# The second bias of group 0: from four TensorE products and a VectorE addition to the DRAM scratch and a GpSimd addition

## The chip, the cores and the metric

The kernel runs on one core of a Trainium2 chip. The metric is the device time of one execution in microseconds, the median over runs. Times inside an execution come from one profiled execution, counted from the start of its span. PE is TensorE, DVE is VectorE, ACT is ScalarE, POOL is GpSimd, SP is SyncE, whose queue issues most DMAs.

## What is computed

`x` holds 64 graphs of 128 nodes with 128 features. The reference adds to `x` one masked graph attention of its layer norm, then adds a mixture of experts:

```
x = x + gnn(layernorm(x), adj)
xl = layernorm(x)
logits = mean(xl over nodes) @ Wr + br               # one routing per graph
top 2 of 8 experts per graph, weights w[k]
y[e] = gelu(xl @ W1[e] + b1[e]) @ W2[e] + b2[e]
x = x + layernorm(sum_k w[k] * y[top[k]] + xl) * gamma + beta
```

All in float32. The sum over the two chosen experts of `w[k] * b2[e]` is one row of 128 numbers per graph; this text calls it the second bias. It is the same for all 128 nodes of the graph.

## The kernel before

The 64 graphs are worked in 16 groups of G = 4. A first phase (to about 128 us) does the attention and leaves, for each group, `xl_res` (the layer norm), `xlT_res` (its transpose) and `x_res`. A short routing phase follows, with many small dependent steps between PE, DVE and ACT, and then the experts phase, from about 134 us to the end. Every engine has its own program, and the order on each engine is written out by hand; semaphores join them.

The experts phase, per graph b = 4g + j:

- **Picks.** The two chosen experts' W1 (with b1 columns) are copied from `w1_sb` to `w1_pick[:, j]`. For j = 1 and 2 DVE copies them (`pick`, line 993). For j = 0 and 3 SP issues two DMAs (`pick` on SP, line 321), counted by the semaphores `w1_moved[0]` and `w1_moved[1]`. In group 0 DVE copies j = 0, 1, 3 and SP moves j = 2.
- **hidden(g, j)** (PE, line 1316): four float32 products, recorded as eight instructions, into one of the banks q, k, p, y. It waits for the pick and for the gelu of the graph four earlier.
- **gelu** (ACT, line 710): four activations into `hT`.
- **experts(b)** (PE, line 1327): four products into one of the banks v, w, s, t, two graphs behind hidden: PE alternates hidden(g, j) and experts(4g + j - 2).
- **z** (DVE, line 1045): `xl_res += w[k] * y[k]` for k = 0, 1, straight from the bank. The first z of a group waits until the second bias has been added to `xl_res` (semaphore `res_ready`, for group 0 `first_res_ready`). Behind z come `bn_stats` (line 1050) and, at the next group's first graph, `bn_aggr` (line 1055).
- **root, scale, shift, add** (POOL, lines 479 to 487, 462, 466, 470): the second layer norm's root, gamma, beta (added ahead to `x_res`, line 466), and the sum. ACT applies the root (`unit`, line 718). SP stores the group.

The second bias, before the change. Once the weights are known, PE computes it for all 64 graphs in one product (`dense_bias`, line 1286, bank_t); DVE copies it to `bias2` (line 1024); SP writes it to the DRAM scratch `bias2_dram` (line 362), waits until that has landed, and then loads it back one group at a time, broadcast to all 128 partitions (`load_bias2`, line 328, 256 KB into `b2bc`), group 1 on the semaphore `bias2_in[1]`, group 2 on `bias2_in[0]`, and so on by turns. POOL adds it to `xl_res` (line 498). Group 0 doesn't wait for that: behind the product of `dense_bias` PE computes its bias rows already broadcast, one product per graph into bank_s (line 1289), and DVE adds the bank to `xl_res` (line 1027).

On SP's queue the order around the change is: two picks of group 0, the places tables, pick(1, 0) (two DMAs), the scratch write, the wait for its landing, load_bias2(1), and then `group_step` for g = 1, 2, ...: pick(g, 0) (not for g = 1), load_bias2(g + 1), the store of group g - 5, pick(g, 3). In each step load_bias2 waits for the load two before it on the same semaphore: on line 344, `16 * (i + c // 2)`, with i = 0 and c = g in the steps that are written out (g = 1 to 5); a value of 0 means no wait.

On POOL the order is, for each g: the bias addition for g (not for 0), root(g - 2), the shifts (two at g = 0, three at g = 1, then one), scale and add for g - 3.

Of the kernel before, what the change touches and what calls it, by code (L numbers as in the profile page):

```python
# [22 lines left out]
ALU = mybir.AluOpType  # L23
# [3 lines left out]
P = 128  # L27
G = 4
# [11 lines left out]
def wait(engine, semaphore, value):  # L40

    if not isinstance(value, int) or value > 0:
        engine.wait_ge(semaphore, value)
# [9 lines left out]
def run_steps(engine, body, first, loop_from, loop_to, end):  # L53


    for s in range(first, loop_from):
        body(0, s)
    with engine.Fori(loop_from // 2, loop_to // 2) as i:
        body(i, 0)
        body(i, 1)  # L60
    for s in range(loop_to, end):
        body(0, s)


def build(nc, x, adj, Wv, bv, Wk, bk, Wq, bq, Wo, bo, Wr, br, W1, b1, W2, b2, gamma, beta, out):
    GRAPHS, NODES, D = x.shape
    E, _, FF = W1.shape
# [7 lines left out]
    def live(g):  # L75
        return not isinstance(g, int) or 0 <= g < GROUPS
# [16 lines left out]
    with ctx:  # L93
# [6 lines left out]
        def sem(name):  # L100
            return ctx.enter_context(nc.semaphore(name))
# [3 lines left out]
        xl_res = sb("xl_res", [P, GRAPHS * D])  # L105
        xlT_res = sb("xlT_res", [P, GRAPHS * P])
        b2bc = sb("b2bc", [P, GRAPHS * D])
# [9 lines left out]
        b2_sb = sb("b2_sb", [E, D])  # L117
# [22 lines left out]
        stats = sb("stats", [P, 2, 2 * G, 6])  # L140
        mv = sb("mv", [P, 2, 2 * G, 2])
# [24 lines left out]
        denseT = sb("denseT", [E, GRAPHS])  # L166
# [10 lines left out]
        b_p, b_t, b_s, b_y, b_q, b_k, b_v, b_w = (bank("bank_" + n) for n in "ptsyqkvw")  # L177
# [40 lines left out]
        bias2_in = [sem(f"bias2_in{n}") for n in range(2)]  # L218
# [1 line left out]
        w1_picked = sem("w1_picked")  # L220
        w1_moved = [sem(f"w1_moved{j}") for j in range(2)]
        h_in_psum, gelu_done, e_in_psum = sem("h_in_psum"), sem("gelu_done"), sem("e_in_psum")
        res_ready, first_res_in_psum, first_res_ready = (
            sem("group_res_ready"), sem("first_res_in_psum"), sem("first_res_ready"))
        z0_done, z_done, zstats_done = sem("z0_done"), sem("z_done"), sem("zstats_done")
        ln2_chain, ln2_ready, unit_ready = (
            sem("ln2_chain"), sem("group_ln2_ready"), sem("group_unit_ready"))
# [11 lines left out]
        def group(tensor, g):  # L239

            return tensor[:, bass.ds(g * GD, GD)]

        def graph(tensor, b):

            return tensor[:, bass.ds(b * D, D)]
# [34 lines left out]
        def _(sp):  # L280
# [46 lines left out]
            def load_bias2(g, n):  # L327
                sp.dma_start(group(b2bc, g), bias2_v[bass.ds(g, 1), :]
                             .broadcast_to([P, GD])).then_inc(bias2_in[n], 16)
# [9 lines left out]
            def group_step(i, c):  # L339
                g = 2 * i + c  # L340
                if live(g) and not (isinstance(g, int) and g == 1):
                    pick(g, 0)
                if live(g + 1):
                    wait(sp, bias2_in[(c + 1) % 2], 16 * (i + c // 2))
                    after(sp, bias2_in[(c + 1) % 2], i, 16)
                    load_bias2(g + 1, (c + 1) % 2)
                if live(g - STORE_LAG):
                    store(g - STORE_LAG)
                if live(g):
                    pick(g, G - 1)  # L350

            at = row_places(mybir.EngineType.SP, w1_row, 2, W1C)
# [9 lines left out]
            sp.dma_start(bias2_dram, bias2[:, :]).then_inc(bias2_out, 16)  # L362
            sp.wait_ge(bias2_out, 16)
            load_bias2(1, 1)
            run_steps(sp, group_step, 1, 6, GROUPS - 2, GROUPS - 3 + STORE_LAG)
            for n in range(2):
                sp.wait_ge(half_final_ready, n + 1)
# [8 lines left out]
        def _(pool):  # L376
# [115 lines left out]
            def group_step(i, c):  # L492

                g = 2 * i + c
                if live(g) and not (isinstance(g, int) and g == 0):
                    wait(pool, bias2_in[c % 2], 16 * (i + (c + 1) // 2))
                    after(pool, bias2_in[c % 2], i, 16)
                    nc.gpsimd.tensor_tensor(group(xl_res, g), group(xl_res, g), group(b2bc, g),  # L498
                                            ALU.add).then_inc(res_ready, 1)
                if live(g - 2):  # L500
                    root(g - 2, c % 2)
                for n in SHIFT_ORDER.get(g, (g,)):
                    shift(n)
                if live(g - 3):
                    wait(pool, unit_ready, g - 2)
                    after(pool, unit_ready, g)
                    scale(g - 3)
                    wait(pool, scaled, g - 2)
                    wait(pool, shifted, min(g + 1, GROUPS))
                    add(g - 3)  # L510
# [241 lines left out]
        def _(dve):  # L752
# [212 lines left out]
            vec = nc.vector  # L965
# [48 lines left out]
            for k in range(TOP):  # L1014
# [8 lines left out]
            dve.wait_ge(route_pe, 5)  # L1023
            vec.tensor_copy(bias2[:, :], b_t[0:GRAPHS, TOP * GRAPHS:TOP * GRAPHS + D]
                            ).then_inc(bias2_ready, 1)
            dve.wait_ge(first_res_in_psum, 1)
            vec.tensor_tensor(group(xl_res, 0), group(xl_res, 0), b_s[:, :], ALU.add
                              ).then_inc(first_res_ready, 1)
            dve.wait_ge(experts_ready, 3)


            def z_of(g, j, k):
                b = g * G + j
                by = y_banks[j]
                at = k * D
                if k == 0:
                    dve.wait_ge(e_in_psum, b + 1)
                    if j == 0:
                        if isinstance(g, int) and g == 0:
                            dve.wait_ge(first_res_ready, 1)  # L1040
                        else:
                            dve.wait_ge(res_ready, g)
                else:
                    dve.wait_ge(z0_done, b + 1)
                vec.scalar_tensor_tensor(graph(xl_res, b), by[:, at:at + D],  # L1045
                                         w_bc[:, k, bass.ds(b, 1)], graph(xl_res, b),
                                         ALU.mult, ALU.add).then_inc((z0_done, z_done)[k], 1)

            def z_stats(b, j):
                vec.bn_stats(stats[:, 0, j, :], graph(xl_res, b)).then_inc(zstats_done, 1)  # L1050

            def aggregate(g, par):
                wait(dve, ln2_ready, g - 1)
                for j in range(G):
                    op = vec.bn_aggr(mv[:, par, j, :], stats[:, 0, j, :])
                op.then_inc(ln2_aggr, 1)

            def group_step(i, c, chain, picks):

                g = 2 * i + c  # L1060
                if picks:
                    at = pick_places((g + 1) * G + 1, G - 2)
                if chain:
                    dve.wait_ge(zstats_done, g * G)
                for j in range(G):
                    if picks and 0 < j < G - 1:
                        pick(g + 1, j, at[TOP * (j - 1):])
                    z_of(g, j, 0)
                    if chain and j == 0:
                        aggregate(g - 1, (c + 1) % 2)  # L1070
                    if j > 0:
                        dve.wait_ge(z_done, g * G + j)
                        z_stats(g * G + j - 1, j - 1)
                    z_of(g, j, 1)
                dve.wait_ge(z_done, g * G + G)
                z_stats(g * G + G - 1, G - 1)

            dve.wait_ge(w1_at_ready, 16)
            group_step(0, 0, False, True)
            for g in range(1, GROUPS - 1):  # L1080
                group_step(0, g, True, True)
            g = GROUPS - 1
            dve.wait_ge(zstats_done, g * G)
            aggregate(g - 1, 0)
# [18 lines left out]
            for j in range(G):  # L1103
                dve.wait_ge(last_centred, j + 1)
                op = vec.scalar_tensor_tensor(graph(x_res, g * G + j), b_k[:, j * D:(j + 1) * D],
                                              rstd[:, 1, j:j + 1], graph(x_res, g * G + j),
                                              ALU.mult, ALU.add)
# [5 lines left out]
        def _(pe):  # L1113
# [170 lines left out]
            def dense_bias():  # L1284
                pe.wait_ge(route_dve, 19)
                nc.tensor.matmul(b_t[0:GRAPHS, TOP * GRAPHS:TOP * GRAPHS + D], denseT[:, :],
                                 b2_sb[:, :], start=True, stop=True).then_inc(route_pe, 1)
                for j in range(G):
                    op = nc.tensor.matmul(b_s[:, j * D:(j + 1) * D],
                                          denseT[:, j:j + 1].broadcast_to([E, P]), b2_sb[:, :],  # L1290
                                          start=True, stop=True)
                op.then_inc(first_res_in_psum, 1)


            pe.wait_ge(w2_in, 16)
# [39 lines left out]
            def group_step(g):  # L1335
                at = places(mybir.EngineType.PE, w2_at, g * G - LAG, G, FC * D)
                for j in range(G):
                    hidden(g, j)
                    if isinstance(g, int) and j == 0:
                        pe.wait_ge(first_res_ready, 1)  # L1340
                    if isinstance(g, int) and j == 1:
                        pe.wait_ge(bias2_ready, 1)
                    experts(g * G + j - LAG, (j - LAG) % G, at[TOP * j:TOP * j + TOP])
# [40 lines left out]
```

## Time and profile before

| | us |
|---|---|
| median of 3 runs (range) | 262.15 (261.92 to 263.98) |
| the profiled execution, its own time | 262.51 |
| its span, first to last instruction | 260.4 |
| PE busy | 244.1 |
| ACT busy | 202.6 |
| POOL busy | 197.2 |
| DVE busy | 190.1 |

The span is what the trace shows; the execution's own time is some 2 us longer, for what lies around it. The execution shown took 0.36 us more than the median. Matmuls are pipelined and their ends are modelled, so neighbouring PE rows overlap by some 0.1 us; the distance between starts is the pace.

### The profile page before, as it was taken

How to read it: one execution, taken by the hardware profiler on the slowest of the kernel's cores; microseconds unless marked ns; L12 is line 12 of the kernel's file. 1: busy time of each engine (PE TensorE's matmuls, PEld its weight loads, DVE VectorE, ACT ScalarE, POOL GpSimd, SP SyncE). 2: the span in 40 equal slices, each digit the busy share in tenths (PEclk: the TensorE clock that was granted, in tenths of full speed). 3: DMA queues.
4: the chain of work that ended last, by engine and by line, in shares of the span. 5: the costliest groups of instructions: out<-in, count | busy, mean ns of one | idle time of the engine just before them, and what ended most of it. 6: DMA issues, size and time to landing. Idle time of an engine off the chain costs nothing.

```text
span 260.4 us, 6940 instructions
## 1 busy us (share of the span) xinstructions
PE 244.1 (94%) x1778; PEld 210.5 (81%) x1779; DVE 190.1 (73%) x807; ACT 202.6 (78%) x660; POOL 197.2 (76%) x295
## 2 busy tenths in 40 slices
PE   8799999999999999997699799999999999999990
PEld 5377666767776777786698798999999999999990
DVE  3766888999999999997554686566665656656665
ACT  2458888989999999988556467888888888888980
POOL 4556377878886887865403499999999999997795
PEclk9799999999999999999979999999999999999996
DMA  6999965000000000000011442354455444544333
GB/s 191 266 290 288 291 220 145 4 0 1 3 1 3 0 1 3 3 0 3 1 42 48 166 138 90 98 160 142 141 162 160 125 154 129 161 142 142 122 102 101
DMA packets 39263, 27.59 MB, mean 106 GB/s; under 512 B 2619, under 2 KB 36758, under 8 KB 39238
## 3 DMA queue, kind: packets, MB, share of 16 engines
q1 hardware_dynamic: 38560, 26.86, 35.1%
q10 hardware_dynamic: 582, 0.27, 0.4%
q0 software_dynamic: 96, 0.20, 0.3%
q8 instruction: 8, 0.13, 0.2%
q14 instruction: 17, 0.14, 0.2%
HBM read 14.90 MB, written 4.23 MB: 73 GB/s over the span
## 4 chain that ended last, share of the span: by engine, by line
PE 54%; POOL 22%; issue 9%; ACT 5%; DVE 4%; DMA 4%; SPq 1%; DVEq 0%; POOLq 0%; ACTq 0%
POOL xl_res L393 11%; PE bank_q L1316 5%; PE bank_k L1316 5%; PE bank_y L1316 5%; PE bank_t L1327 4%; PE bank_p L1316 4%; PE bank_s L1327 4%; POOL score L407 4%; PE bank_v L1327 4%; PE bank_w L1327 4%; PE bank_v L1178 2%; POOL neg_mask L422 2%; PE bank_k L1178 2%; PE bank_q L1178 2%; PE bank_w L1138 2%
## 5 line engine op out<-in xcount | busy, mean ns | idle before, releaser
L393 POOL TENSOR_SCALAR xl_res<-x_res,neg_mean,rstd 128x128 f32<-128x128 f32 x114 | 53.3, 482 | 21.1 <-DVE rstd L793 20.1
L1128 PEld LDWEIGHTS bank_t<-ident,xl_res 128*128 128x128 f32 x116 | 14.2, 141 | 17.3 <-issue 10.4
L466 POOL TENSOR_TENSOR x_res<-x_res,beta_bc 128x512 f32<-128x512 f32 x16 | 20.3, 1275 | 9.2 <-DVE w_bc L1019 9.2
L718 ACT ACTIVATE xl_res<-xl_res,neg_mr,rstd (+1 forms) x60 | 26.8, 513 | 0.0
L710 ACT ACTIVATE hT<-bank_p,w_pick 128x128 f32<-128x128 f32 x64 | 18.3, 373 | 9.1 <-PE bank_p L1316 9.1
L562 ACT ACTIVATE prob<-score,neg_max 128x128 f32<-128x128 f32 x64 | 24.9, 405 | 0.5 <-DVE neg_max L806 0.4
L710 ACT ACTIVATE hT<-bank_k,w_pick 128x128 f32<-128x128 f32 x64 | 18.3, 370 | 8.9 <-PE bank_k L1316 8.9
L407 POOL TENSOR_TENSOR score<-score,neg_mask 128x512 f32<-128x512 f32 x15 | 19.0, 1269 | 7.2 <-DVE score L823 7.2
L498 POOL TENSOR_TENSOR xl_res<-xl_res,b2bc 128x512 f32<-128x512 f32 x15 | 19.1, 1274 | 5.9 <-DMA b2bc<-bias_scratch 5.9
L1045 DVE SCALAR_TENSOR_TENSOR xl_res<-bank_v,w_bc,xl_res 128x128 f32<-128x128 f32 x32 | 10.8, 337 | 15.5 <-PE bank_v L1327 13.1
L993 DVE COPY w_pick<-w_sb 128x258 f32 x66 | 20.0, 345 | 1.8 <-DVE w_row L982 1.0
L710 ACT ACTIVATE hT<-bank_q,w_pick 128x128 f32<-128x128 f32 x64 | 18.3, 374 | 3.7 <-PE bank_q L1316 3.6
L1045 DVE SCALAR_TENSOR_TENSOR xl_res<-bank_t,w_bc,xl_res 128x128 f32<-128x128 f32 x32 | 11.0, 343 | 13.5 <-PE bank_t L1327 13.3
L710 ACT ACTIVATE hT<-bank_y,w_pick 128x128 f32<-128x128 f32 x64 | 18.4, 388 | 2.9 <-PE bank_y L1316 2.9
L1050 DVE BATCH_NORM_STATS2 stats<-xl_res 128x6 f32<-128x128 f32 x64 | 18.3, 286 | 0.6
L1128 PE MATMUL bank_t<-ident,xl_res 128*128 128x128 f32 x116 | 17.6, 274 | 1.1 <-POOL xl_res L393 1.1
L571 ACT ACTIVATE rel<-bank_y,rden 128x128 f32<-128x128 f32 x56 | 16.0, 368 | 3.2 <-PE bank_y L1138 3.2
L1316 PE MATMUL bank_y<-xlT_res,w_pick 128*128 (+1 forms) x128 | 17.0, 276 | 1.4 <-DMA w_pick<-w_sb 1.4
L1178 PE MATMUL bank_q<-xlT_res,wq_sb 128*128 128x512 f32 x32 | 16.8, 606 | 1.2 <-ACT xlT_res L602 1.2
L1316 PE MATMUL bank_q<-xlT_res,w_pick 128*128 (+1 forms) x128 | 17.3, 278 | 0.5 <-ACT hT L710 0.5
L470 POOL TENSOR_TENSOR x_res<-x_res,xl_res 128x512 f32<-128x512 f32 x13 | 16.5, 1269 | 1.0
L1178 PE MATMUL bank_k<-xlT_res,wk_sb 128*128 128x512 f32 x32 | 17.2, 622 | 0.0
(177 smaller groups left out, 733.9 us busy)
## 6 DMA issues: line engine op xcount, KB each, us to landing
w_pick<-w_sb SPq DMA_DIRECT2D x62, 129.0 KB, 2.0
x_res<-in_x SPq DMA_DIRECT2D x16, 256.0 KB, 5.4
b2bc<-in_adj SPq DMA_DIRECT2D x16, 256.0 KB, 5.4
b2bc<-bias_scratch SPq DMA_DIRECT2D x15, 256.0 KB, 3.4
out<-x_res SPq DMA_DIRECT2D x13, 256.0 KB, 3.4
w_sb<-in_L_ffn_W SPq DMA_DIRECT2D x1, 1024.0 KB, 7.1
out<-x_res SPq DMA_DIRECT2D x4, 128.0 KB, 1.9
out<-x_res ACTq DMA_DIRECT2D x2, 128.0 KB, 1.9
```

The costliest lines, as they stand in the source:

```text
L393: op = nc.gpsimd.tensor_scalar(graph(xl_res, g * G + j), graph(x_res, g * G + j), neg_mean[:, par, n:n + 1], rstd[:, par, n:n + 1], ALU.ad ...
L407: nc.gpsimd.tensor_tensor(score[:, g % 2, :], score[:, g % 2, :], neg_mask[:, :], ALU.add).then_inc(score_ready, 1)
L466: nc.gpsimd.tensor_tensor(by_graph(group(x_res, g)), by_graph(group(x_res, g)), repeat(beta_bc[:, :], G), ALU.add).then_inc(shifted, 1)
L562: last = nc.scalar.activation(prob[:, j * P:(j + 1) * P], score[:, par, j * P:(j + 1) * P], ACT.Exp, bias=neg_max[:, par, j:j + 1], accum_ ...
L710: last = nc.scalar.activation(hT[:, j, at:at + P], h_banks[j][:, at:at + P], ACT.Gelu, bias=w1_pick[:, j, k, FF + f:FF + f + 1])
L718: last = nc.scalar.activation(graph(xl_res, g * G + j), graph(xl_res, g * G + j), ACT.Identity, scale=rstd[:, at, j:j + 1], bias=neg_mr[:, ...
L993: vec.tensor_copy(w1_pick[:, j, k, :], w1_sb[:, bass.ds(at[k], W1C)]).then_inc(w1_picked, 1)
L1045: vec.scalar_tensor_tensor(graph(xl_res, b), by[:, at:at + D], w_bc[:, k, bass.ds(b, 1)], graph(xl_res, b), ALU.mult, ALU.add).then_inc((z ...
L1128: op = nc.tensor.transpose(dst[:, j * P:(j + 1) * P], src[:, j * P:(j + 1) * P], ident[:, :])
L1178: nc.tensor.matmul(dst[:, :], w[:, :], group(xlT_res, s), start=True, stop=True).then_inc(done, 1)
L1316: op = nc.tensor.matmul(h_banks[j][:, at:at + P], w1_pick[:, j, k, f * P:(f + 1) * P], graph(xlT_res, b), start=True, stop=True)
L1327: op = nc.tensor.matmul(y_banks[j][:, k * D:(k + 1) * D], hT[:, j, (k * FC + f) * P:(k * FC + f + 1) * P], w2_sb[:, bass.ds(at[k] + f * D, ...
```

## The change

Group 0 takes its second bias like the other groups. PE's four products and DVE's addition go. SP issues load_bias2(0) behind load_bias2(1), on `bias2_in[0]`, and the waits of SP and POOL on the `bias2_in` semaphores count that load too. POOL adds it at g = 1, behind the addition for group 1, once DVE has made all of group 0's z (the sum is the same in either order), and then signals `first_res_ready`. DVE's z of group 0 no longer wait for the bias. The statistics of group 0 move: DVE takes its four `bn_stats` and its aggregation in one piece, in a `stats` half of their own, in its step for g = 1 ahead of the copies for j = 2.

```diff
@@ SP, group_step @@
                 if live(g + 1):
-                    wait(sp, bias2_in[(c + 1) % 2], 16 * (i + c // 2))
+                    wait(sp, bias2_in[(c + 1) % 2], 16 * (i + (c + 1) // 2))
                     after(sp, bias2_in[(c + 1) % 2], i, 16)
                     load_bias2(g + 1, (c + 1) % 2)
...
             sp.wait_ge(bias2_out, 16)
             load_bias2(1, 1)
+            load_bias2(0, 0)
             run_steps(sp, group_step, 1, 6, GROUPS - 2, GROUPS - 3 + STORE_LAG)
@@ POOL, group_step @@
                 if live(g) and not (isinstance(g, int) and g == 0):
-                    wait(pool, bias2_in[c % 2], 16 * (i + (c + 1) // 2))
+                    wait(pool, bias2_in[c % 2], 16 * (i + c // 2 + 1))
                     after(pool, bias2_in[c % 2], i, 16)
                     nc.gpsimd.tensor_tensor(group(xl_res, g), group(xl_res, g), group(b2bc, g),
                                             ALU.add).then_inc(res_ready, 1)
+                if g == 1:
+                    pool.wait_ge(bias2_in[0], 16)
+                    pool.wait_ge(z_done, G)
+                    nc.gpsimd.tensor_tensor(group(xl_res, 0), group(xl_res, 0), group(b2bc, 0),
+                                            ALU.add).then_inc(first_res_ready, 1)
@@ DVE, end of the routing @@
-            dve.wait_ge(first_res_in_psum, 1)
-            vec.tensor_tensor(group(xl_res, 0), group(xl_res, 0), b_s[:, :], ALU.add
-                              ).then_inc(first_res_ready, 1)
@@ DVE, z_of @@
                     if j == 0:
-                        if isinstance(g, int) and g == 0:
-                            dve.wait_ge(first_res_ready, 1)
-                        else:
-                            dve.wait_ge(res_ready, g)
+                        wait(dve, res_ready, g)
@@ DVE, statistics @@
+            def first_group_stats():
+                dve.wait_ge(first_res_ready, 1)
+                for j in range(G):
+                    z_stats(j, j, 1)
+                dve.wait_ge(zstats_done, G + 1)
+                aggregate(0, 0, 1)
@@ DVE, group_step @@
                 for j in range(G):
+                    if g == 1 and j == 2:
+                        first_group_stats()
                     if picks and 0 < j < G - 1:
                         pick(g + 1, j, at[TOP * (j - 1):])
                     z_of(g, j, 0)
                     if chain and j == 0:
                         aggregate(g - 1, (c + 1) % 2)
-                    if j > 0:
+                    if j > 0 and g > 0:
                         dve.wait_ge(z_done, g * G + j)
                         z_stats(g * G + j - 1, j - 1)
                     z_of(g, j, 1)
...
             for g in range(1, GROUPS - 1):
-                group_step(0, g, True, True)
+                group_step(0, g, g > 1, True)
@@ PE, dense_bias @@
                 nc.tensor.matmul(b_t[0:GRAPHS, TOP * GRAPHS:TOP * GRAPHS + D], denseT[:, :],
                                  b2_sb[:, :], start=True, stop=True).then_inc(route_pe, 1)
-                for j in range(G):
-                    op = nc.tensor.matmul(b_s[:, j * D:(j + 1) * D],
-                                          denseT[:, j:j + 1].broadcast_to([E, P]), b2_sb[:, :],
-                                          start=True, stop=True)
-                op.then_inc(first_res_in_psum, 1)
@@ PE, group_step @@
                     hidden(g, j)
-                    if isinstance(g, int) and j == 0:
-                        pe.wait_ge(first_res_ready, 1)
```

## Rows read from the trace of the kernel before

**Rows 1.** The page: the last chain's shares of the span, by engine.

```profile
PE 54%; POOL 22%; issue 9%; ACT 5%; DVE 4%; DMA 4%; SPq 1%; DVEq 0%; POOLq 0%; ACTq 0%
```

**Rows 2.** That chain in order of time, 139 to 150 us, and late: start, us, what.

```profile
139.27 0.37 PE bank_t L1286 x2
...
139.98 3.81 DMA bias_scratch<-bias
...
143.80 0.36 SPq L328
...
144.21 0.44 SPq L328
...
145.92 2.60 DMA w_pick<-w_sb
...
148.56 1.16 PE bank_y L1316 x8
...
240.19 0.91 PE bank_t L1327 x8
```

**Rows 3.** PE's timeline, 139 to 155 us: start, us, line, operation, count [idle before].

```profile
139.56 1.15 PE L1289 MATMUL bank_s<-b_sb,denseT 8*128 8x128 f32 x8
140.65 1.16 PE L1327 MATMUL bank_w<-w_sb,hT 128*128 x8
...
148.56 1.16 PE L1316 MATMUL bank_y<-xlT_res,w_pick 128*128 128x128 f32 x8 [1.40 <-DMA w_pick<-w_sb]
149.56 1.06 PE L1327 MATMUL bank_w<-w_sb,hT 128*128 x8
...
154.04 1.06 PE L1316 MATMUL bank_p<-xlT_res,w_pick 128*128 x8
```

**Rows 4.** SP's queue, 147.4 to 148.2 us: both issues of pick(2, 0).

```profile
147.18 1.13 SPq L321 DMA_DIRECT2D w_pick<-w_sb  x2
```

**Rows 5.** DMA issues: load(1); loads (1) and (2); a pick at 137.5. Last: us to landing.

```profile
b2bc<-bias_scratch SPq DMA_DIRECT2D x1, 256.0 KB, 3.1
...
b2bc<-bias_scratch SPq DMA_DIRECT2D x2, 256.0 KB, 3.4
...
w_pick<-w_sb SPq DMA_DIRECT2D x1, 129.0 KB, 2.0
```

**Rows 6.** Stretches: us, busy of PE, PEld, DVE, ACT, POOL; granted clock; DMA share; GB/s.

```profile
128.50:129.00 0.50, 0.00 (x0) 0.00 (x0) 0.28 (x2) 0.15 (x1) 0.50 (x2) 1.00 0.00 0
...
129.50:130.00 0.50, 0.45 (x3) 0.43 (x4) 0.22 (x1) 0.00 (x0) 0.00 (x0) 0.50 0.00 0
...
132.50:133.00 0.50, 0.50 (x3) 0.41 (x2) 0.21 (x2) 0.00 (x0) 0.00 (x0) 0.61 0.00 0
...
147.00:148.00 1.00, 0.16 (x2) 0.00 (x0) 0.00 (x0) 0.45 (x2) 0.98 (x1) 1.00 0.67 227
```

**Rows 7.** DVE's timeline, 140 to 153 us.

```profile
140.75 0.69 DVE L1027 TENSOR_TENSOR xl_res<-xl_res,bank_s 128x512 f32<-128x512 f32 x1 [0.80 <-PE bank_s L1289]
...
142.58 0.49 DVE L993 COPY w_pick<-w_sb 128x258 f32 x2
...
146.25 0.29 DVE L1050 BATCH_NORM_STATS2 stats<-xl_res 128x6 f32<-128x128 f32 x1
148.41 0.35 DVE L1045 SCALAR_TENSOR_TENSOR xl_res<-bank_v,w_bc,xl_res 128x128 f32<-128x128 f32 x1 [1.87 <-POOL xl_res L498]
148.68 0.37 DVE L1055 BATCH_NORM_AGGREGATE mv<-stats 128x2 f32<-128x6 f32 x4
...
151.57 1.93 DVE L993 COPY w_pick<-w_sb 128x258 f32 x2
```

**Rows 8.** POOL's timeline, 147 to 152 us, and its first idle time after that.

```profile
147.02 1.26 POOL L498 TENSOR_TENSOR xl_res<-xl_res,b2bc 128x512 f32<-128x512 f32 x1 [5.90 <-DMA b2bc<-bias_scratch]
148.24 3.83 POOL L466 TENSOR_TENSOR x_res<-x_res,beta_bc 128x512 f32<-128x512 f32 x3
...
237.05 0.19 POOL L479 TENSOR_SCALAR ln_var<-mv 128x4 f32<-128x4 f32 x1 [1.42 <-DVE mv L1055]
```

More of the change, by code:

```diff
@@ L222, in build @@
         h_in_psum, gelu_done, e_in_psum = sem("h_in_psum"), sem("gelu_done"), sem("e_in_psum")
-        res_ready, first_res_in_psum, first_res_ready = (
-            sem("group_res_ready"), sem("first_res_in_psum"), sem("first_res_ready"))
+        res_ready, first_res_ready = sem("group_res_ready"), sem("first_res_ready")
         z0_done, z_done, zstats_done = sem("z0_done"), sem("z_done"), sem("zstats_done")
@@ L1047, in z_of, with z_stats, aggregate @@
                                          ALU.mult, ALU.add).then_inc((z0_done, z_done)[k], 1)
-            def z_stats(b, j):
-                vec.bn_stats(stats[:, 0, j, :], graph(xl_res, b)).then_inc(zstats_done, 1)
-            def aggregate(g, par):
+            def z_stats(b, j, at=0):
+                vec.bn_stats(stats[:, at, j, :], graph(xl_res, b)).then_inc(zstats_done, 1)
+            def aggregate(g, par, at=0):
                 wait(dve, ln2_ready, g - 1)
                 for j in range(G):
-                    op = vec.bn_aggr(mv[:, par, j, :], stats[:, 0, j, :])
+                    op = vec.bn_aggr(mv[:, par, j, :], stats[:, at, j, :])
                 op.then_inc(ln2_aggr, 1)
+            def first_group_stats():
[4 more added lines that the diff above has]
+                aggregate(0, 0, 1)
             def group_step(i, c, chain, picks):
@@ L1074, in group_step @@
                     z_of(g, j, 1)
-                dve.wait_ge(z_done, g * G + G)
-                z_stats(g * G + G - 1, G - 1)
+                if g > 0:
+                    dve.wait_ge(z_done, g * G + G)
+                    z_stats(g * G + G - 1, G - 1)
             dve.wait_ge(w1_at_ready, 16)
```

## The prediction

> **What bounds the kernel now.** I read the page first: the chain that ended last runs 54% over TensorE (PE) and 22% over GpSimd (POOL) [rows 1]. Then I read that chain in order of time around the change, since a share over the whole span says nothing of one microsecond in it, and then each engine's timeline there. Until 139.6 us it runs through PE. Then it leaves PE: DMA of the second bias to the DRAM scratch (139.98, 3.81 us), two issues on SP's queue at line 328 (143.80 and 144.21: load_bias2 of groups 1 and 2), the second half of the pick DMA for group 1, graph 3 (issued 145.92, landed 2.60 us later), and PE again at 148.56 [rows 2]. So between 140 and 148.5 PE's own work sets nothing: PE finished the experts of graph 4 at about 147.15, and stood 1.40 us until that pick landed [rows 3]. From 148.56 PE is the chain again, eight products per block and 0.89 us per block, to about 241 us [rows 2], and what follows there on DVE and POOL starts from PE's last blocks. A microsecond lost by PE after 148.56 is a microsecond of the whole; one won by PE before 147 is not.
>
> **What is removed.** (1) Four float32 products at line 1289, recorded as eight instructions, 1.15 us on the timeline and 1.09 from their start at 139.56 to the next block at 140.65 [rows 3]. All PE work behind them to the end of graph 4 comes 1.09 us earlier, so PE stands at hidden(1,3) from 146.06. That pays only if the pick there comes earlier, and none of the steps in its chain [rows 2] starts earlier: the bias product in bank_t is issued ahead of the removed four, so the scratch write still starts at 139.98. The 1.09 us turn into wait: 0. (2) DVE's addition at line 1027, 0.69 us after 0.80 us of idling, also 0: DVE still idles 1.87 us later, for POOL's addition to group 1 [rows 7]. (3) PE's wait on first_res_ready, 0: no idle time stands in front of its bank_s block.
>
> **What SP's queue gets.** After the scratch has landed SP issues load(1), then the new load(0), then enters its steps with g = 1. There load(2) used to have no wait, the value being 16*(0 + 1//2) = 0. Now it is 16*(0 + 2//2) = 16 on bias2_in[0]: SP waits until load(0) has landed. Behind that wait, in program order, stand load(2), both halves of pick(1,3), both of pick(2,0), load(3) and everything later. Later values of the wait are met by the same loads as before.
>
> The new load(0) is issued where load(2) was, at 144.21. Its landing is bounded by rows: load(1) alone took 3.1 us, and the median of the two together is 3.4, so the second took 3.7 [rows 5]; load(0) is now the second of the pair, but without the pick that followed at 145.27. I take the middle, 3.4, and keep 3.1 to 3.7. It lands at 147.61, and with 0.04 us to wake up, load(2) goes out at 147.65, which is 3.44 us later than before. The second half of pick(1,3) goes out 1.71 us behind load(2) (145.92 - 144.21 [rows 2]), at 149.36. It took 2.60 us behind 512 KB of bias loads; a pick with nothing around it takes 2.0 [rows 5]. With one load in front I take 2.3: landed at 151.66, PE restarts at 151.7 in place of 148.56. **Plus 3.1 us**; from the ends (3.1 and 2.0; 3.7 and 2.6) plus 2.5 to 3.7.
>
> The Trainium skill, "DMA: Bandwidth & Descriptors", section "Anatomy of one DMA", gives a DMA some 2.0 us fixed and its bytes at 436 GB/s; an estimate from it for 256 KB is 2.6 us, and by that the sum would be 0.8 us smaller. No load of this trace [rows 5] came in under 3.1, so the rows decide.
>
> pick(2,0), the next in the queue, was issued second at about 147.80 [rows 4]; at 151.24 it lands at 153.3. PE wants it 1.9 us of blocks plus its restart after 151.7, at 153.6: 0, with 0.3 us to spare.
>
> **What the longer stand does to PE's clock.** PE now stands from 146.06 to 151.7, 5.6 us. Before, the 1.40 us stand went by with a granted clock of 1.00. But at 128.5 to 129.5 PE stood idle between two tiny routing products, and from 129.5 the granted clock was 0.50 (1.2 in place of 2.4 GHz) until 132.9, with PE busy throughout [rows 6]. The nearest row for a stand of 5.6 us is the one after which the clock fell. A half-rate stretch of 3.4 us with PE on the path loses 1.7. If part of it falls into the stand that part is free; if it lasts twice as long it loses 3.4. Bounds 0 and 3.4, and I take **plus 1.7**.
>
> The Trainium skill, "TensorE: Matmul & The Clock Gate", section "HAM oscillation", describes just this pattern, a DMA wait between groups of matmuls after which the next group starts at half rate; by it the sum is 4.8, and by the row of the 1.40 us stand alone it would be 3.1.
>
> **What POOL and DVE get.** POOL adds group 0 right after group 1 (147.02 + 1.26 [rows 8]): one more addition of the same 128x512 shape, 1.27 us, to 149.55, load(0) and the four z's of group 0 being done by then. Its three shifts (3.83 us [rows 8]) end at 153.4, load(2) has landed at about 151, and addition 2 ends 1.3 us later than before, against z(2,0), which comes with PE some 3 us or more later: 0. POOL's later work without a pause ends at 235.6, where it idled 1.42 us for DVE [rows 8]; 1.27 more fits even if PE did not move.
>
> DVE loses the four bn_stats and the aggregation of group 0 at their old places and gets them in one piece at g = 1, j = 2, ahead of the copies pick(2,2). z(1,1) follows experts(5), which now end 3.1 us later; before, it was done when the copies of pick(2,2) began at 151.57, so now at 154.7. Then come four bn_stats (0.29 us the last of a group, less where they overlap) and four bn_aggr in 0.37, about 1.4 us, to 156.1. The two copies took 1.93 us beside POOL's additions and shifts, and 0.49 at 142.58 where POOL was idle [rows 7]; POOL is then waiting for this very aggregation, so 156.6. PE wants pick(2,2) at 154.04 + 3.1 = 157.1 [rows 3] at full clock, later at half: 0, and 0.9 us late if the copies were slow again. ScalarE wants the root of group 0, four small POOL instructions behind that aggregation, only after gelu(2,2), over 2 us after 157.1: 0.
>
> **Sum.** 3.1 + 1.7 = 4.8 us. The profiled execution took 262.51 us with a span of 260.4, the median of the runs is 262.15; the same 4.8 on the median gives **267.0 us**, 1.8% slower. Own range: +2.5 + 0 to +3.7 + 3.4, cut at both ends, 264.7 to 269.2.
>
> **Rivals.**
> - The clock holds through the stand: +3.1, 265.3 us. For it: the 1.40 us stand that cost nothing. Against: four times the length, and the fall at 129.5.
> - The clock stays down for a second stretch: +3.1 + 3.4, 268.7 us. For it: PE's work restarts late in a stretch in which it mostly stood. Against: the fall at 129.5 ended after about 3.4 us [rows 6].
> - DVE becomes late: the clock holds and pick(2,2) comes 0.7 to 0.9 us after PE wants it: +3.9, 266.0 us. Needs POOL's additions beside the copies, which the order of POOL's queue speaks against.
> - SP passes its new wait at once, so that only one more issue of 0.44 us [rows 2] lies ahead of pick(1,3): 262.6 us. Against: nothing else adds to bias2_in[0] before.
> - **Not slower**: PE's restart at 148.56 was not for the pick but for POOL's addition to group 1, which ended at 148.28, DVE taking it up at 148.41 [rows 7]; both stand within 0.3 us of PE's restart. Then the restart stays where it is, SP's new wait delays only DMAs that have slack, and the time is 262.15, or 261.1 if the removed 1.09 us came through too. It decides only if the pick landed well before 148.5. Against: hidden() at line 1316 waits for w1_moved and for gelu of the graph four earlier, never for the residual, and the pick's landing, 148.52, is 0.04 before the restart.
>
> **Numbers.** Forecast 0.70, clock holds 0.12, second stretch 0.08, DVE late 0.04, wait passed at once 0.03, not slower 0.03. The range 264.7 to 269.2 takes in the first four but for the lower tail of the clock case and the far end of the second. A measurement of this kernel can tell about 1%, 2.6 us, from no change: slower by over that (above 264.8) 0.91, within it 0.08 (the last two and a piece of the clock case), faster 0.01, since no step here can win more than the 1.09 us.
>
> **What would show it.** In the changed profile: scratch write still at 140; load(1) and load(0) back to back at 143.8 and 144.2; SP's queue idle some 3 us for a bias load; load(2) at 147.6; the pick at 149.4; PE idle 5 to 6 us ahead of its bank_y block at 151.7; a granted clock of 0.50 within the blocks after it; POOL with two additions back to back at 147 to 149.6 and no long wait after; from some 160 us the same 0.89 us per block. Wrong would be: a restart of PE before 150, a clock of 1.00 throughout, or a second stand of PE before 165.

## The result and the profile after

The changed kernel takes 267.23 us (median of 4 runs, 264.09 to 267.49), the kernel before 263.06 beside it (4 runs); the ratio is 1.0183, 95% interval 1.013 to 1.0237: slower, clear of noise. Medians are over all runs and ratios over those in the faster of two states alone, so a ratio need not be the quotient of two medians (here 1.016). The profiled execution took 267.21 us with a span of 265.4, 5.0 us over the span before. 267.0 was forecast, 4.8 us over a median of 262.15. The ratio gives 4.8 us too; by the medians beside each other it is 4.2, as a fourth run of the kernel before, 264.83 us, moved its median up by 0.9. That the two totals agree to 0.2 us is therefore in part luck.

The chain of the changed kernel in order of time, 140 to 159 us (start us, us, what); it answers to [rows 2]:

```profile
139.89 0.29 DVE bias L1029
...
140.20 3.07 DMA bias_scratch<-bias
...
143.28 0.36 SPq L327
...
143.69 3.54 DMA b2bc<-bias_scratch
...
147.24 0.34 SPq L327
...
148.85 2.41 DMA w_pick<-w_sb
...
151.30 2.08 PE bank_y L1320 x8
153.38 1.71 PE bank_w L1331 x8
155.09 1.71 PE bank_q L1320 x8
156.79 1.29 PE bank_s L1331 x8
158.08 0.89 PE bank_k L1320 x8
```

There is a new link in it: the landing of a bias load, 3.54 us, between two issues of SP. SP's own list of waits has it as a wait that was not there before:

```profile
SPq L327 <- DMA b2bc<-bias_scratch: 3.1, 1, 3.1
```

PE's timeline; the bracket is the idle time ahead of the instruction (answers to [rows 3]):

```profile
139.78 1.16 PE L1331 MATMUL bank_w<-w_sb,hT 128*128 x8
...
145.25 1.06 PE L1331 MATMUL bank_v<-w_sb,hT 128*128 x8
151.30 2.08 PE L1320 MATMUL bank_y<-xlT_res,w_pick 128*128 128x128 f32 x8 [5.00 <-DMA w_pick<-w_sb]
...
163.28 1.06 PE L1320 MATMUL bank_q<-xlT_res,w_pick 128*128 x8
```

The bank_w block starts right behind the product of the bias, so the removed 1.09 us are gone from there, and PE reaches hidden(1,3) at 146.3. There it stands 5.00 us instead of 1.40. The next four blocks are long because of the clock. Stretches, with the granted clock third from the end ([rows 6]):

```profile
147.00:148.00 1.00, 0.00 (x0) 0.00 (x0) 0.00 (x0) 0.00 (x0) 1.00 (x2) 1.00 0.00 0
...
150.00:151.00 1.00, 0.00 (x0) 0.00 (x0) 0.55 (x1) 0.00 (x0) 1.00 (x2) 0.83 0.50 171
151.00:152.00 1.00, 0.70 (x3) 0.70 (x4) 0.00 (x0) 0.00 (x0) 1.00 (x2) 0.50 0.52 177
...
156.00:157.00 1.00, 1.00 (x6) 1.00 (x6) 0.97 (x8) 0.08 (x1) 0.00 (x0) 0.50 0.50 170
157.00:158.00 1.00, 1.00 (x9) 1.00 (x8) 0.50 (x4) 1.00 (x4) 0.62 (x3) 0.75 0.28 94
```

The clock fell to half (1.2 GHz) at about 150.7, during the stand, and came back at 157.5: 6.8 us. GpSimd's timeline ([rows 8]) shows the two additions back to back, then the shifts, and an idle wait of 3.09 us for VectorE's aggregation, where nothing of it is on the chain:

```profile
146.65 1.26 POOL L498 TENSOR_TENSOR xl_res<-xl_res,b2bc 128x512 f32<-128x512 f32 x1 [5.29 <-DMA b2bc<-bias_scratch]
147.87 1.26 POOL L503 TENSOR_TENSOR xl_res<-xl_res,b2bc 128x512 f32<-128x512 f32 x1
149.09 3.80 POOL L466 TENSOR_TENSOR x_res<-x_res,beta_bc 128x512 f32<-128x512 f32 x3
...
157.21 0.34 POOL L479 TENSOR_SCALAR ln_var<-mv 128x4 f32<-128x4 f32 x1 [3.09 <-DVE mv L1054]
```

VectorE's statistics of group 0 in one piece, and the copies of pick(2,2) right behind them ([rows 7]):

```profile
155.84 0.86 DVE L1049 BATCH_NORM_STATS2 stats<-xl_res 128x6 f32<-128x128 f32 x4
156.74 0.38 DVE L1054 BATCH_NORM_AGGREGATE mv<-stats 128x2 f32<-128x6 f32 x4
157.04 0.47 DVE L998 COPY w_pick<-w_sb 128x258 f32 x2
```

Where the 5.0 us are: the bias copy that starts the chain came 0.22 us later; from it to PE's restart at hidden(1,3) 11.41 us instead of 8.89, so 2.52 more; from the restart to hidden(3,0) 11.98 instead of 9.74, so 2.24 more (the half-rate blocks cost 2.08 - 1.16, 1.71 - 0.89, 1.71 - 0.92 and 1.29 - 0.89, together 2.93 us, and a stand that PE had before hidden(3,0) is gone). The sum is 4.98. That stand is in PE's timeline of the kernel before, 0.52 us of idling and 0.69 in the distance between starts (158.30 - 156.72 - 0.89); 2.93 - 0.69 is the 2.24:

```profile
158.30 1.15 PE L1316 MATMUL bank_q<-xlT_res,w_pick 128*128 x8 [0.52 <-ACT hT L710]
```

### The profile page after: what moved, and what is told of

It is laid out like the page before. It is cut to its first block, busy times and chain, and to the rows that moved or that the text cites. A ratio compares the mean times of both kernels' runs of the same rounds, so it can differ in the third digit from the quotient of the medians.

```text
span 265.4 us, 6928 instructions
## 1 busy us (share of the span) xinstructions
PE 245.2 (92%) x1770; PEld 212.6 (80%) x1771; DVE 189.1 (71%) x806; ACT 202.6 (76%) x660; POOL 198.4 (75%) x296
## 4 chain that ended last, share of the span: by engine, by line
PE 49%; POOL 25%; issue 10%; DMA 5%; DVE 4%; ACT 4%; SPq 1%; DVEq 0%; POOLq 0%; ACTq 0%
POOL xl_res L393 14%; POOL score L407 5%; PE bank_q L1320 5%; PE bank_y L1320 5%; PE bank_k L1320 5%; PE bank_w L1331 5%; PE bank_s L1331 5%; PE bank_v L1331 4%; PE bank_t L1331 4%; PE bank_p L1320 4%; POOL neg_mask L422 3%; DMA b2bc<-bias_scratch 1%; PE bank_v L1187 1%; DMA x_res<-in_x 1%; DMA bias_scratch<-bias 1%
## 5 line engine op out<-in xcount | busy, mean ns | idle before, releaser
L1320 PE MATMUL bank_y<-xlT_res,w_pick 128*128 (+1 forms) x128 | 17.9, 285 | 5.0 <-DMA w_pick<-w_sb 5.0
L1320 PEld LDWEIGHTS bank_y<-xlT_res,w_pick 128*128 128x128 f32 x128 | 16.4, 200 | 5.2 <-DMA w_pick<-w_sb 5.2
L998 DVE COPY w_pick<-w_sb 128x258 f32 x66 | 17.9, 314 | 1.7 <-DVE w_row L987 1.0
L1320 PE MATMUL bank_q<-xlT_res,w_pick 128*128 (+1 forms) x128 | 18.1, 286 | 0.0
L1331 PE MATMUL bank_w<-w_sb,hT 128*128 x128 | 17.9, 285 | 0.0
```

Source lines behind the costliest of these rows:

```text
L1320: op = nc.tensor.matmul(h_banks[j][:, at:at + P], w1_pick[:, j, k, f * P:(f + 1) * P], graph(xlT_res, b), start=True, stop=True)
L1331: op = nc.tensor.matmul(y_banks[j][:, k * D:(k + 1) * D], hT[:, j, (k * FC + f) * P:(k * FC + f + 1) * P], w2_sb[:, bass.ds(at[k] + f * D, ...
```

## The experiments

Ratios are to the kernel before on the same chip in the same rounds, with 95% intervals. Single executions of one kernel spread by several microseconds (the kernel before: 258.5 to 266.6 over all its runs), so each profile is also read from the start of VectorE's bias copy ("from the copy"): before, PE's restart at hidden(1,3) comes 8.89 us from it, with the scratch write landing in 3.81.

**The wait alone taken away.** A third semaphore for load(0), and the old counts:

```diff
-        bias2_in = [sem(f"bias2_in{n}") for n in range(2)]
+        bias2_in = [sem(f"bias2_in{n}") for n in range(3)]
...
-                    wait(sp, bias2_in[(c + 1) % 2], 16 * (i + (c + 1) // 2))
+                    wait(sp, bias2_in[(c + 1) % 2], 16 * (i + c // 2))
...
-            load_bias2(0, 0)
+            load_bias2(0, 2)
...
-                    wait(pool, bias2_in[c % 2], 16 * (i + c // 2 + 1))
+                    wait(pool, bias2_in[c % 2], 16 * (i + (c + 1) // 2))
...
-                    pool.wait_ge(bias2_in[0], 16)
+                    pool.wait_ge(bias2_in[2], 16)
```

> The changed kernel, but load(0) counts on a semaphore of its own, so that SP no longer waits for its landing ahead of load(2) and pick(1,3). SP theory (the wait on SP is the price): PE restarts its bank_y block of group 1 about 0.5 us later than in the kernel before, at 148.3 to 149.5 us instead of 151.3, its stand is 2.3 to 3.4 us, and the time is 262.0 to 263.0 us, or up to 264.5 if the granted clock falls after the stand. Rival, GpSimd and VectorE (the extra addition and the statistics in one piece are the price): these stay as they are, so the time stays at 266 to 267.5 us.

Measured: 261.59 us, ratio 1.0054 (1.001 to 1.0098), beside a median of 261.88 for the kernel before. Its PE timeline:

```profile
147.61 1.16 PE L1320 MATMUL bank_y<-xlT_res,w_pick 128*128 128x128 f32 x8 [1.36 <-DMA w_pick<-w_sb]
...
153.50 1.15 PE L1320 MATMUL bank_p<-xlT_res,w_pick 128*128 x8 [0.21 <-DVE w_pick L998]
```

The stand is 1.36 us, the blocks keep their pace, and all of GpSimd's and VectorE's new work is still in it. By the ratios some 70% of the loss go with the wait, and what is left lies between nothing and 1%. The scratch write landed in 1.99 us in this execution, which is why the stand is shorter and the restart 0.7 us earlier than the least expected; with the write taken off, the restart comes 5.78 us from the copy against 5.08 before, the price of one more issue and load ahead of the pick. The 0.21 us at 153.50 are VectorE's: its statistics of group 0 end there at 151.7, and the two copies of pick(2,2) behind them took 1.74 us, beside GpSimd's addition to group 2 from 151.87, against 0.47 in the changed kernel, where GpSimd stood waiting. That is the rival of the late VectorE, at less than its price.

**The wait alone added**, to the kernel before, with a load of group 0 that nobody uses:

```diff
-                    wait(sp, bias2_in[(c + 1) % 2], 16 * (i + c // 2))
+                    wait(sp, bias2_in[(c + 1) % 2], 16 * (i + (c + 1) // 2))
...
             load_bias2(1, 1)
+            load_bias2(0, 0)
...
-                    wait(pool, bias2_in[c % 2], 16 * (i + (c + 1) // 2))
+                    wait(pool, bias2_in[c % 2], 16 * (i + c // 2 + 1))
```

> The kernel before, with nothing removed, plus the load of group 0 (its data unused) and the waits that count it. The load and the wait alone. SP theory: PE stands from 147.1 until 151.3 to 151.7 us, the clock falls after it, and the time is 265 to 267.5 us, nearly all of the loss. Rival (GpSimd and VectorE are the price): 262 to 263 us.

Measured: 265.33 us, ratio 1.0129 (1.0043 to 1.0215). Its chain, and a stretch behind PE's restart:

```profile
143.95 3.99 DMA b2bc<-bias_scratch
...
149.56 2.57 DMA w_pick<-w_sb
...
152.17 1.81 PE bank_y L1317 x8
153.98 1.71 PE bank_w L1328 x8
```

```profile
153.00:154.00 1.00, 1.00 (x7) 1.00 (x7) 0.00 (x0) 0.00 (x0) 0.83 (x3) 0.50 0.59 130
```

The same new link, and the same fall of the clock after a stand of 3.29 us, with VectorE's and GpSimd's work as it was. Against the rival: most of the loss, 1.3 of 1.8 to 1.9%, is there without their part; what is left lies within the intervals.

**The clock.** Products of ones in the stand, into the bank that hidden(1,3) writes next:

```diff
+                if isinstance(g, int) and g == 1 and j == 3:
+                    pe.wait_ge(gelu_done, b - G + 1)
+                    keep_busy(h_banks[j], 18)
```

> The changed kernel, with 18 products of ones in the stand ahead of hidden(1,3), into the bank that it writes next; their results are overwritten. If the half-rate clock after the stand is 2.9 us of the loss: granted clock 1.00 in the blocks from 151.3 us, 0.89 us per block, and 263.8 to 265.3 us. If what follows the stand was slow for another reason (VectorE, DMA landings): no change, 267 us.

Measured: 266.87 us, ratio 1.0188 (1.0091 to 1.0286). The expectation failed on my sizing: 18 products took 7.94 us, not 5, so they themselves held the pick's user up to 154.78. They do show full pace at once behind them, with a granted clock of 1.00:

```profile
147.01 7.94 PE L1126 MATMUL bank_y<-ones 128*128 128x256 f32 x36
154.78 1.05 PE L1323 MATMUL bank_y<-xlT_res,w_pick 128*128 128x128 f32 x8
```

With 10 products (`keep_busy(h_banks[j], 10)`), and beside it the changed kernel again:

> The changed kernel, with 10 products of ones in the stand instead of the 18 that took 7.9 us: some 4.4 us, so that they end about when the pick lands. If the clock is the second part of the loss: granted clock 1.00 after the restart near 151 us, 0.89 us per block, and 1.5 to 3 us under the changed kernel run beside it. If not: the same time as the changed kernel.

> The changed kernel once more, beside the others on one chip: 1.3 to 1.9% over the kernel before; its PE stand is 4 to 5.5 us and the clock falls after it.

Measured: 265.1 us, ratio 1.0098 (1.0058 to 1.0137), against 267.12, ratio 1.0194 (1.0126 to 1.0262) for the changed kernel. First the one kept busy, its timeline and a stretch:

```profile
148.07 4.48 PE L1126 MATMUL bank_y<-ones 128*128 128x256 f32 x20
153.71 1.16 PE L1323 MATMUL bank_y<-xlT_res,w_pick 128*128 128x128 f32 x8 [1.16 <-DMA w_pick<-w_sb]
```

```profile
154.00:155.00 1.00, 1.00 (x11) 1.00 (x11) 0.00 (x0) 0.09 (x1) 1.00 (x1) 1.00 0.49 167
```

and the changed kernel in its second profile:

```profile
152.71 2.07 PE L1320 MATMUL bank_y<-xlT_res,w_pick 128*128 128x128 f32 x8 [4.86 <-DMA w_pick<-w_sb]
154.57 1.73 PE L1331 MATMUL bank_w<-w_sb,hT 128*128 x8
156.14 1.06 PE L1320 MATMUL bank_q<-xlT_res,w_pick 128*128 x8
```

```profile
154.00:155.00 1.00, 1.00 (x6) 1.00 (x6) 0.00 (x0) 0.18 (x1) 1.00 (x2) 0.50 0.73 156
```

PE waits for the same pick, but with work in the stand the granted clock stays at 1.00, and 2.0 us of the medians come back. So the clock is a part of its own. How large it is on average is known only roughly: the mean granted clock of whole executions, which every run has, was 0.98 with the products and 0.968 without, but 0.975 in the kernel before beside them, so some of the 2.0 us can be half-rate time elsewhere. In this second profile the half-rate time was about 3.4 us and cost two long blocks, some 1.6 us (2.07 - 1.16 and 1.73 - 1.06), not the 2.9 of the first.

**The removal alone**: the kernel before without the four products and VectorE's addition, so that the second bias of group 0 is left out of the sum.

```diff
-                for j in range(G):
-                    op = nc.tensor.matmul(b_s[:, j * D:(j + 1) * D],
-                                          denseT[:, j:j + 1].broadcast_to([E, P]), b2_sb[:, :],
-                                          start=True, stop=True)
-                op.then_inc(first_res_in_psum, 1)
...
-            vec.tensor_tensor(group(xl_res, 0), group(xl_res, 0), b_s[:, :], ALU.add
-                              ).then_inc(first_res_ready, 1)
```

> The kernel before without the four products and without VectorE's addition: the second bias of group 0 is left out. If the removed 1.09 us only turn into wait: PE restarts at 148.5 us as before after a stand of 2.5 us, and the time is 261.8 to 262.8 us, or some 1.5 us more if the clock falls after the longer stand. If they come through: 261.0 us.

Measured: 261.47 us, ratio 0.997 (0.9924 to 1.0016): not told apart from nothing, nor quite from the full 1.09 us (0.9958). Its profile:

```profile
147.13 1.16 PE L1305 MATMUL bank_y<-xlT_res,w_pick 128*128 128x128 f32 x8 [1.45 <-DMA w_pick<-w_sb]
```

PE stands 1.45 us for the pick although its scratch write landed in 2.67 us, 1.1 sooner than in the profile before. From the copy, less the write, the restart comes at 5.19 us (7.86 - 2.67) against 5.08 before: the pick's chain sets it, and the removed work went into the stand.

**Queue places.** The rest asks what would be needed for a gain. In the kernel before, pick(1,3) ahead of the wait for the scratch:

```diff
             sp.dma_start(bias2_dram, bias2[:, :]).then_inc(bias2_out, 16)
+            pick(1, G - 1)
             sp.wait_ge(bias2_out, 16)
...
-                if live(g):
+                if live(g) and not (isinstance(g, int) and g == 1):
                     pick(g, G - 1)
```

> The kernel before, with one move on SP's queue: pick(1,3) is issued right behind the scratch write, ahead of the wait for its landing, instead of behind two bias loads. If PE's stand before hidden(1,3) is that pick's place in the queue and nothing else: no stand there, PE restarts up to 1.4 us sooner (less where the scratch write lands quickly and the stand is short anyway), and the time is 0.3 to 1.4 us under the kernel before. Rival (GpSimd's addition to group 1 sets the restart): no change.

Measured: 262.48 us, ratio 1.0014 (0.9972 to 1.0057), no gain. The stand at hidden(1,3) is gone, though the scratch write took 3.65 us, so GpSimd's addition was not what PE waited for. It is close behind, though: PE stands next at VectorE's copies, and the chain comes to them through the scratch write, load(1) (143.92, 3.11 us) and that very addition. First the addition in the chain, then PE's timeline:

```profile
147.10 1.28 POOL xl_res L499
```

```profile
153.74 1.15 PE L1317 MATMUL bank_p<-xlT_res,w_pick 128*128 x8 [0.51 <-DVE w_pick L994]
```

Then the changed kernel with load(0) on its own semaphore (as above), pick(1,3) and pick(2,0) ahead of it, and VectorE's picks for group 2 one graph earlier:

```diff
-                if live(g) and not (isinstance(g, int) and g == 1):
+                if live(g) and not (isinstance(g, int) and g <= 2):
                     pick(g, 0)
...
-                if live(g):
+                if live(g) and not (isinstance(g, int) and g == 1):
                     pick(g, G - 1)
...
             sp.dma_start(bias2_dram, bias2[:, :]).then_inc(bias2_out, 16)
+            pick(1, G - 1)
             sp.wait_ge(bias2_out, 16)
             load_bias2(1, 1)
-            load_bias2(0, 0)
+            pick(2, 0)
+            load_bias2(0, 2)
...
+                    if g == 1 and j < G - 2:
+                        pick(g + 1, j + 1, at[TOP * j:])
-                    if picks and 0 < j < G - 1:
+                    elif g != 1 and picks and 0 < j < G - 1:
                         pick(g + 1, j, at[TOP * (j - 1):])
```

> The changed kernel with the load of group 0 on its own semaphore, pick(1,3) ahead of the wait for the scratch, pick(2,0) ahead of the load of group 0, and VectorE's picks for group 2 one graph earlier. SP theory: with nothing of PE's queued behind a bias load, the removed 1.09 us and the old stand both come through: no stand over 0.5 us on PE between 140 and 160 us, clock 1.00 there, 1 to 2.5 us under the kernel before. If GpSimd's extra addition and VectorE's statistics in one piece cost something of their own, PE stands for a VectorE pick or the residual at 148 to 160 us, and the time is that of the kernel before or above.

Measured: 263.36 us, ratio 1.0032 (0.9997 to 1.0067). PE runs from 135.4 to 158 without a stand, and then pays it back. GpSimd's timeline first, then PE's:

```profile
151.30 1.27 POOL L505 TENSOR_TENSOR xl_res<-xl_res,b2bc 128x512 f32<-128x512 f32 x1 [2.01 <-DMA b2bc<-bias_scratch]
```

```profile
159.05 1.15 PE L1324 MATMUL bank_k<-xlT_res,w_pick 128*128 x8 [0.87 <-DVE w_pick L1000]
161.70 1.15 PE L1335 MATMUL bank_t<-w_sb,hT 128*128 x8 [1.50 <-ACT hT L717]
```

Here the load of group 0 landed late (4.39 us, issued behind pick(2,0)), GpSimd waited 2.01 us for it with everything of its own queued behind, and PE met the lateness some 7 us on. That is what GpSimd's part can cost when PE is not late.

Last, three kernels with pick(1,3) first and VectorE's picks earlier: on the kernel before; on the changed one with load(0) on its own semaphore and the loads in the order (1), (0), (2); and on the kernel before with one GpSimd addition more (`tensor_tensor(neg_mask, prob, probT)` at g = 1).

> The kernel before (PE's four products and VectorE's addition kept), with pick(1,3) ahead of the wait for the scratch and VectorE's picks for group 2 one graph earlier. If those two queue places are all that stops PE between 146 and 158 us: no PE stand over 0.3 us there and 0.5 to 1.9 us under the kernel before. If GpSimd's place in the chain (scratch, load, addition, z) stops PE anyway: no change.

> The changed kernel with load(0) on its own semaphore, load order (1), (0), (2) kept, pick(1,3) ahead of the wait and VectorE's picks for group 2 one graph earlier. If the removed 1.09 us come through once nothing of PE's is queued behind the loads: 0.5 to 1.1 us under the run of the kernel before with the same two moves. If GpSimd's extra 1.27 us and VectorE's statistics take it back: equal to that run or above it, with VectorE waiting for GpSimd's addition to group 2.

> The kernel before with the same two moves, plus one more GpSimd addition of 128x512 behind the one for group 1 (into a buffer that is free by then). GpSimd's 1.27 us alone. If they are hidden: the same as without it within 0.3 us. If GpSimd is what holds the stretch once PE is free: 0.5 to 1.3 us more.

Measured: 264.42 us, ratio 1.0128 (1.0054 to 1.0202); 261.48, 1.0 (0.9957 to 1.0044); 262.32, 1.0044 (0.9999 to 1.0089). The first is no use as a base: its mean granted clock (median of the runs) is 0.967, against 0.975 in the kernel before. In its profile PE has no idle time over 0.2 us from 131 to 175 us, and yet the clock fell, at 143.1 us, while it was busy:

```profile
142.71 1.76 PE L1330 MATMUL bank_w<-w_sb,hT 128*128 x8
144.27 1.91 PE L1319 MATMUL bank_q<-xlT_res,w_pick 128*128 128x128 f32 x8
```

```profile
144.00:145.00 1.00, 1.00 (x7) 1.00 (x6) 0.96 (x4) 0.00 (x0) 0.00 (x0) 0.50 0.46 151
```

Since the extra addition came out below its own base, whether 1.27 us of GpSimd cost anything in that order stays open; no idle time of PE over 0.2 us between 138 and 175 us shows in its profile. The second, level with the kernel before, stands for hidden(2,0) instead:

```profile
151.72 1.15 PE L1323 MATMUL bank_q<-xlT_res,w_pick 128*128 x8 [1.63 <-DMA w_pick<-w_sb]
```

None of the orders tried was measurably faster than the kernel before; for the second a gain of up to 0.4% is not excluded, and from the copy to the end of the span its profile is 1.6 us shorter (119.1 against 120.7).

## Why the prediction was right, and where it was not

- **The wait on SP's queue**, forecast +3.1 us, is shown from both sides: taken away, the loss shrinks to 0.5%; added alone, it makes 1.3%. The load took 3.54 us (3.4 forecast), the pick 2.41 (2.3). From the copy and less the scratch write, PE's restart moved from 5.08 to 8.34 us, +3.26 (8.23 in the second profile, 8.96 with the wait alone added). In the profiles themselves it moved by 2.52 only, because I carried the scratch write's 3.81 us over unchanged and it landed in 3.07.
- **The landing of the load** ahead of the wait was 3.54, 3.99, 3.62 and 3.48 us in four of the profiles that wait for it. The Trainium skill's estimate ("DMA: Bandwidth & Descriptors", section "Anatomy of one DMA") of 2.6 us is under the first by 0.9; that section's fit is of DMAs issued by GpSimd, and this one is issued by SP.
- **The clock**, forecast +1.7 us, is the term that was mis-sized: in the first profile it stayed at half for 6.8 us and cost 2.9 us, the rival to which I gave 0.08; in the second, and in that of the wait alone added, it stayed at half for 3.4 us and cost some 1.6. By the medians of the two kernels run side by side it is about 2.0 us, against 1.7 forecast. In the three profiles with a stand of 3.3 to 5.0 us the clock fell about when the stand ended, and around the stands of up to 1.63 us it held. The Trainium skill, "TensorE: Matmul & The Clock Gate", section "HAM oscillation", describes the fall after a DMA wait, and the three traces agree. The fall in the kernel without a stand shows that a DMA wait is not the only way to it.
- **The row behind the clock's fall** carried less than I made of it. The prediction took it for the nearest row to a stand of 5.6 us, but PE had idled there only 1.12 us, less than the 1.40 us that cost nothing, and in the first profile of the changed kernel the clock fell at 126.8 us, ahead of that idle time. So the fall was forecast rightly from a row that does not show it. PE's timeline of the kernel before:

```profile
129.55 0.38 PE L1265 MATMUL bank_s<-rt,r 64*64 64x8 f32 x2 [1.12 <-DVE r L972]
```

- **The stand before hidden(3,0)**, 0.69 us from start to start in the profile before, went away. The prediction read PE as the chain from 148.56 to 241 us without a break and had no term for it; the chain before leaves PE for ScalarE from 155.12 to 158.30. That and the quicker scratch write offset the clock's excess in the profile, so the sum fits better than its terms: in part luck.
- **The removed 1.09 us** were forecast to become wait. The profile of the removal alone says so; its time does not exclude a gain of up to 0.8%.
- **GpSimd and VectorE**, forecast at nothing, were late nowhere on the chain of the changed kernel: the copies of pick(2,2) took 0.47 us and were there at 157.5, ahead of hidden(2,2) at 159.7. With the clock held by 10 products PE did not wait for them either. Of the signs listed, "no long wait after" for GpSimd's additions missed: it waited 3.09 us for VectorE's aggregation, at no cost. All this holds only as long as PE is late: with PE freed, VectorE's copies held it for 0.21 us, and in the reordered kernel the late load of group 0 came through GpSimd.
- The rival that ended on the other side (PE restarts for GpSimd's addition) fell with the pick moved first: the stand went, the addition stayed.

## What to carry to other kernels

Here one wait in the queue that issues DMAs was paid by everything behind it in that queue, 3.26 us at PE's restart: before moving a load there, write down what stands behind it and who needs that first. Counting a new transfer on a shared semaphore can put a wait where the old count had none; a semaphore of its own takes that wait away. In these profiles PE's stands of 3.3 to 5.0 us cost their length and then a stretch at half clock, those up to 1.63 us their length alone; and the work taken off PE ahead of a wait for something else went into the stand and brought nothing that could be measured.

## What the hardware showed unexpectedly

- One 32 KB write to DRAM, the same instruction at nearly the same time, landed in 1.8 to 3.81 us over the profiles (3.81, 3.07, 1.99, 1.82, 2.67, 3.65, 3.28, 3.31 and 3.04 in nine of them). It stands on the chain of both kernels, so the stand of 1.40 us read in the profile before is not a fixed cost: by an estimate from these numbers (3.81 - 1.40) it would be gone with a write of 2.4 us.
- Half-rate stretches come and go between executions of code that is the same up to there. The profile before has one at 10 us and one of 3.4 us at 129.5; the first profile of the changed kernel has none at 10 us and one of about 6.8 us at 126.8; its second has one at 9 us and one of 6.8 us at 128.7, and its bias copy began at 141.44 us instead of 139.67 and 139.89. Most of the spread between executions goes with this: in one set of runs of the kernel before, the shortest span, 256.5 us, had a mean granted clock of 0.988, the longest, 264.5, one of 0.954. A single profile is therefore best read from a common event close ahead of the change.
- In the kernel before with pick(1,3) first and VectorE's picks earlier, the granted clock fell at 143.1 us although PE had been busy since 130.4. Why is open; no run tried it.
